# VectorE's order in a fused attention and expert kernel: the third round's maxima ahead of the next batch's norm statistics

**Trace summary.** One profiled execution on the slowest core, in us unless ns is written; L12 is line 12 of the kernel. 1 busy time (PEld: TensorE's weight loads), 2 busy tenths in 40 slices (PEclk: granted clock), 3 DMA queues, 4 the chain that ended last, 5 costly groups with the idle time before them and its releaser, 6 DMA issues. The chain is left out here.

```text
span 703.4 us, 20911 instructions
## 1 busy us (share of the span) xinstructions
PE 582.4 (83%) x7129; PEld 464.9 (66%) x7130; DVE 470.1 (67%) x1254; ACT 358.3 (51%) x750; POOL 428.3 (61%) x512
## 2 busy tenths in 40 slices
PE   5856878888888889885773299999999999999990
PEld 3634666665666666663552178988988899887770
DVE  0446788898888898897745237666675666765751
ACT  1124565656666556554442076465564655645640
POOL 5313448777777877857666114575665756667643
PEclk9987898998988898897765599999999999999996
DMA  7343334444444444442222741332323323233211
GB/s 245 97 113 103 109 112 125 115 110 133 133 121 132 130 128 133 128 119 75 64 58 66 232 147 31 48 54 38 60 45 45 52 38 48 33 45 50 33 23 22
DMA packets 77133, 63.12 MB, mean 90 GB/s; under 512 B 39084, under 2 KB 72152, under 8 KB 76664
## 3 DMA queue, kind: packets, MB, share of 16 engines
q1 hardware_dynamic: 49512, 30.23, 15.8%
q0 software_dynamic: 14224, 11.95, 11.1%
q10 hardware_dynamic: 13312, 19.80, 8.9%
HBM read 36.04 MB, written 17.54 MB: 76 GB/s over the span
## 5 line engine op out<-in xcount | busy, mean ns | idle before, releaser
L1302 PE MATMUL HP<-xh,W1H 128*128 128x256 f16 (+1 forms) x464 | 119.5, 259 | 0.5 <-issue 0.5
L1303 PE MATMUL HP<-xl,W1H 128*128 128x256 f16 (+1 forms) x464 | 118.5, 257 | 0.0
L1304 PE MATMUL HP<-xh,W1L 128*128 128x256 f16 (+1 forms) x464 | 118.5, 257 | 0.0
L1317 PE MATMUL OP<-W2H,hh 128*128 x392 | 106.9, 273 | 0.0
L1319 PE MATMUL OP<-W2H,hl 128*128 x392 | 106.8, 273 | 0.0
L1318 PE MATMUL OP<-W2L,hh 128*128 x392 | 106.8, 273 | 0.0
L1354 ACT ACTIVATE hf<-HP,stage 128x256 f32<-128x256 f32 (+1 forms) x232 | 88.2, 431 | 23.4 <-PE HP L1304 23.4
L498 POOL DMA_INDIRECT slots<-XR,slotu x60 | 83.3, 1388 | 23.4 <-issue 19.8
L1476 POOL TENSOR_TENSOR xb<-rows,b2s 128x512 f32<-128x512 f32 (+1 forms) x29 | 30.7, 1058 | 100.5 <-DVE stage L1405 88.1
L1397 DVE TENSOR_TENSOR hl<-hf,hh 128x512 f16<-128x512 f32 (+1 forms) x116 | 72.5, 631 | 28.3 <-ACT hh L1364 27.8
L1488 POOL DMA_INDIRECT out<-y,du x49 | 81.6, 1666 | 13.3 <-issue 11.6
(11 more groups left out here) (203 smaller groups left out, 1524.0 us busy)
## 6 DMA issues: line engine op xcount, KB each, us to landing
stage<-in_w ACTq DMA_DIRECT2D x32, 512.0 KB, 6.1
rows<-slots SPq DMA_DIRECT2D x20, 258.0 KB, 2.7
rows<-qkhl SPq DMA_DIRECT2D x96, 41.2 KB
QA<-qkhl SPq DMA_DIRECT2D x96, 41.2 KB
out<-HR SPq DMA_DIRECT2D x15, 128.0 KB
W2L<-in_patch_t SPq DMA_DIRECT2D x6, 288.0 KB, 8.3
H<-in_txt SPq DMA_DIRECT2D x16, 91.0 KB
HR<-in_txt SPq DMA_DIRECT2D x15, 91.0 KB
```

Of the source, the lines that this page charges most:

```text
L1302: mm(out, wh, xh[:, par, k, 0:n], start=(k == 0), stop=False)
L1303: mm(out, wh, xl[:, par, k, 0:n], start=False, stop=False)
L1304: ins = mm(out, wl, xh[:, par, k, 0:n], start=False, stop=(k == KD - 1))
L1317: mm(OP[par][:, half, :], hh[:, par, f, rows], wh, start=(f == 0), stop=False)
```

**Timings so far.**

| what | before |
|---|---|
| median of 3 runs | 705.93 us (705.51 to 709.45) |
| profiled execution, its own time | 705.07 us |
| its span | 703.4 us |
| busy: PE, VectorE, ScalarE, GpSimd | 83%, 67%, 51%, 61% |
| VectorE busy in 60 to 370 us | 253.16 of 310 us |
| TensorE busy in 60 to 370 us | 255.36 of 310 us |
| granted TensorE clock in 60 to 370 us | 0.85 |
| one steady round of the loop (175.40 to 194.83 us) | 19.43 us |

**Computes.**

```
h = concat(cls, patches @ W + b, txt)            # 16 batches x 165 tokens x 256
h = h + attention(layernorm(h))                   # 16 heads of 16, causal, rotary embedding
h = h + moe(layernorm(h))                         # 8 experts, top 2, FF 1024, exact gelu
...
scores = einsum('bhqd,bhkd->bhqk', Q, K) / sqrt(d_k)
attn = softmax(where(causal, scores, -inf))
out = einsum('bhqk,bhkd->bhqd', attn, V)
...
res = x + w2(gelu(w1(x) + b1)) + b2               # per chosen expert
y = sum over the two experts of gate * (normed(res) * gamma + beta)
```

**Patch.** In VectorE's list of one round, `maxima(b - 1, 2)` moves ahead of `norm1_stats(b + 1)`; `maxima(b - 1, 3)` stays behind it. No instruction is added, removed or altered, and the lists of the other engines stay the same.

```diff
                 if there(b - 4):
                     choose(b - 4, link2)
+                if there(b - 1):
+                    maxima(b - 1, 2)
                 if there(b + 1) and there(b):
                     norm1_stats(b + 1)
                 if b == 0:
                     embed(range(3, len(tok_tiles)))
                 if there(b - 1):
-                    maxima(b - 1, 2)
                     maxima(b - 1, 3)
                 if b == NB + 2:
                     residual(b - 3, link3)
```

**Effect.** Slower: a run takes 1.4% more time than it did.

The changed kernel is slower: median 716.61 us of 5 runs (709.74 to 718.02) against 705.93 us (703.11 to 709.45), ratio 1.0136 with a 95% interval of 1.0096 to 1.0175. The forecast was 709.0 us with a range to 713.5.

The account below looks back on a forecast made before the run. The prediction took VectorE to set the pace of a steady attention round. Steady rounds +1.7 us and first rounds +2.4 us summed to +4.1 us, trimmed to +3 us, giving 709.0 us, range 703.5 to 713.5.

Parts of the forecast that it names:

- The gain: VectorE, steady round: the fourth round's maxima end 0.48 us earlier, mostly lost as the residual waits longer for HR's DMA.
- The first rounds: First rounds, no other work hiding the delay: statistics 2.2 us later, some 1 us slack, about +1.2 us in each of two.
- The steady rounds: TensorE's transposes start 0.46 us later, about VectorE's saving: 0 to +0.4 us a round, mean +0.15, over 11 rounds +1.7 us.
- The trim: The summed forecast of +4.1 us was cut to +3 us, since some rounds show no wait for HR.
- The strongest other side: HR and sums in time in most of 14 rounds, each keeping 0.48 us: 701.6 us; faster by over 0.5%: chance 0.15.

**Why the prediction was wrong.**

**Main cause of the measured outcome.** The norm statistics of the next batch end about 1.25 us later, and their result is needed by three engines that each go on in a fixed order. GpSimd's power starts 9.32 us after the rotate instead of 8.05, ScalarE's xn at 10.35 instead of 9.08, TensorE waits 21.2 us for xn in all instead of 2.8, and VectorE's reciprocal waits 0.51 us in a steady round instead of 0.08. With VectorE's order as before and only that power delayed, by three small instructions ahead of it on GpSimd, the kernel took 713.3 us, ratio 1.013, against 716.6 us and 1.0136 for the change. So it is the lateness of the norm, and not the order of VectorE's work as such, that costs the time. By the profiled executions that run holds 0.40 of the 0.65 us a round, with the power 1.07 us late instead of 1.27.

**The gain: right.** The forecast was that the 0.48 us in which VectorE waited for the fourth round's scores would be saved, and lost again at the DMA of HR. The fourth maxima end 9.82 us after rotate instead of 10.24, the wait for HR grew from 0.58 to 1.02 us in the mean, and the residual starts at 11.91 us instead of 11.89. The saving could not be kept because this load hangs on the round's own start: SyncE issues it behind the copies of the keys, which need the turned keys of the same round, 6.68 us after the rotate before and 6.76 us after it in the changed kernel.

**The first rounds: the sum right, its two terms not.** The forecast was +2.4 us for two rounds without other work to hide the delay, from statistics that end 2.2 us later and about 1 us of slack. From the rotate of batch 1 to that of batch 3 it was 36.41 us before and 38.82 after, +2.4 us (+1.1 and +1.3). But counted from the rotate the statistics ended only 1.7 and 1.4 us later, so the slack was about 0.6 and 0.1 us. The two errors cancelled, which is luck.

**The steady rounds: this step failed.** The forecast was 0 to +0.4 us a round, mean +0.15, over 11 rounds, +1.7 us. It was +0.65 us over 12 rounds, +7.8 us. The delay of TensorE's transposes was estimated at 0.46 us from the round shown; they started 0.50 us later in the mean, and the sums behind them 0.57 us later (12.34 after rotate, 11.77 before). The fault is what I did with it. I set it against the 0.48 us that VectorE had saved, in the same text that had already given those 0.48 us to the wait for HR. Nothing was left to set against it: the reciprocal starts 0.50 us later (15.58, 15.08), which is 6.0 of the 7.8 us. From there to the next rotate the round is 4.51 us long instead of 4.36; most of that is one round of 21.00 us in which GpSimd's product for the second norm took 1.22 us instead of 0.20.

**GpSimd's list was not priced.** Behind the delayed power the same engine has, in a fixed order, two selects, the gates, the scatters (DMAs that it issues itself) and the power and product of the second norm. With both ways from the late xn to the sums closed (the sums' main part ahead of the transposes on TensorE, the last exps ahead of xn on ScalarE), the reciprocal's wait fell to 0.02 us and the changed kernel still took 716.8 us, ratio 1.012. The kernel before with the same two orders took 705.6 us, ratio 0.9985. What was left, by the traces of those two kernels, is GpSimd's way: its second product late, ScalarE's second xn at 17.93 us after rotate instead of 16.69 in that control, and VectorE waiting 7.9 us in five rounds for the high half of oT. In the changed kernel itself the waits from 60 to 345 us are 6.8 us for the sums, in nine waits, and 1.8 us for that high half, in two. So the change appears to have two carriers, of which TensorE's is the later one in most rounds; closing it uncovers the other at nearly the same cost in most runs. The first carrier is shown by experiment, the second is read from one profiled execution, the longest of ten; two of the ten came back to 707.5 us.

**The trim was unfounded.** The sum was cut from +4.1 to +3 us for rounds without a wait for HR. In the changed kernel every steady round has that wait, and in nine of the twelve a wait of the reciprocal comes on top of it. Without the trim the forecast would have been 710.0 us, still far from 716.6.

**The strongest other side, refuted.** It had HR and the sums arrive in time, and 701.6 us. Of the twelve steady rounds only two came out shorter, those of batch 3 (18.29 us against 18.98) and of batch 13 (20.11 against 20.22); all twelve have a wait for HR.

**What stays open.** In 5 of the 12 steady rounds of the changed kernel the reciprocal starts 0.5 to 0.9 us after the recorded end of the sums' last matmul, and ScalarE's read of TensorE's next result starts 0.2 to 0.5 us after its recorded end (0.04 to 0.07 us in the kernel before). Both readers are late together, so TensorE itself seems to have finished later than its records say; why, no run here tells. It is no small part: about 3 of the 6.1 us that the reciprocal waited in these twelve rounds lie behind that recorded end, and in the kernel with only the power delayed it reached 1.3 us. How much of the cost is TensorE's lower granted clock (0.82 in 60 to 345 us, against 0.86 before) is also open; the sums took 2.77 us from start to recorded end, against 2.59. Also the share of GpSimd's way in the loss of the changed kernel as it stands was read from its rounds and not isolated by a run: moving GpSimd's second power ahead of the first scatter, to cut that way, slowed the kernel before to a ratio of 1.029.

**What to carry to other kernels.**

An instruction list is not judged by the idle time that it closes on its own engine. Ask first what ends last behind the place where time is saved (here a DMA that takes the whole saving), and then what the instruction that was pushed back feeds, on every engine and down each of their lists, and count its delay in full: a saving that has been spent at one wait can't be set against a delay at another. When one path from a late result is cut and the wait comes back under another name at the same size, look for the next instruction that stands behind the same result on a third engine before calling the theory wrong, and cut it as well on the kernel before, as a control.

**What the runs showed of the hardware.**

A short GpSimd instruction can take as long as a VectorE instruction that runs beside it. The product of 128x2 takes 0.20 us; when it started during VectorE's conversion of a weight tile (two inputs from SBUF, 1.22 us), it took 0.84 to 1.22 us and ended about 0.05 us after that conversion, in each of the six cases seen (one in the changed kernel, five in it with two other orders altered). A scatter issued just after a conversion's start took 2.10 us instead of 1.09. The longest of the six, in the changed kernel, and below it the same product beside a VectorE instruction that has one of its inputs in PSUM, where it took its usual 0.19 us:

```profile
198.46 1.22 DVE L760 SCALAR_TENSOR_TENSOR W2L<-stage,W2H 128x1024 f16<-128x1024 f32 x1
198.51 1.22 POOL L446 TENSOR_TENSOR nb<-nm,rs 128x2 f32<-128x2 f32 x1
...
21.40 0.75 DVE L698 TENSOR_TENSOR W2L<-AS,W2L 128x256 f32<-128x256 f32 x2
21.55 0.19 POOL L446 TENSOR_TENSOR nb<-nm,rs 128x2 f32<-128x2 f32 x1
```

The Trainium skill, on the page "SBUF — State Buffer", section "SBUF: two separate sides", says that the port pair shared by VectorE and GpSimd is an exclusive lock held for the whole instruction, also by a VectorE instruction with two SBUF inputs against a GpSimd instruction that reads SBUF. The trace agrees: in the changed kernel the product ended at 199.73 us, the conversion at 199.68. So a shift of 1.2 us in GpSimd's list can cost more than 1.2 us, by moving a short instruction under a long one. It can also free one: in the kernel before, the second norm's power took 0.84 to 1.62 us in seven of the twelve steady rounds, where it met the conversion of W1, and 0.73 or 0.74 us in the others; in the changed kernel it did so in one.

The recorded end of a matmul was up to 0.9 us ahead of what its readers saw (reciprocal at 176.39 us, recorded end of the sums 175.50). The Trainium skill, page "Perfetto Trace Analysis", section "Tensor Engine Instruction (MATMUL, LD_WEIGHTS)", says that this end is computed from the size of the instruction and a delay of SBUF, not observed. The trace agrees in that the recorded end and the readers part by up to 0.9 us in the changed kernel. So the start of a reader is the safer mark.
